# A windowed-attention, expert and full-attention kernel: the router's light pieces behind V's copy, and the second norm's order and sharing

**Profiler page.** How to read it: one execution, slowest core, us unless ns; L and a number is a source line. 1 busy time by engine, 2 the same in 40 slices (tenths; PEclk the granted TensorE clock), 3 DMA queues, 4 the chain that set the end, 5 groups by cost and what they waited for, 6 DMA issues and landing times. The chain is left out here.

```text
span 1380.4 us, 30747 instructions
## 1 busy us (share of the span) xinstructions
PE 1164.6 (84%) x9252; PEld 971.9 (70%) x9252; DVE 988.0 (72%) x3637; ACT 859.1 (62%) x2301; POOL 719.0 (52%) x739
## 2 busy tenths in 40 slices
PE   2899999999999999999928999179878887379992
PEld 2677777777777777777727999147665666269992
DVE  6677787877778787777655676638886787646674
ACT  3588878787778878778724555167544555145551
POOL 2676668686776868677433666200120312536562
PEclk9999999999999999999958999679989898689996
DMA  7999995000000000000032222300000000122225
GB/s 236 216 215 217 211 210 99 2 17 2 13 6 5 13 1 17 1 12 8 10 141 68 75 69 63 128 0 1 7 21 7 24 11 17 37 67 73 73 67 187
DMA packets 116462, 91.33 MB, mean 66 GB/s; under 512 B 8859, under 2 KB 105134, under 8 KB 116064
## 3 DMA queue, kind: packets, MB, share of 16 engines
q1 hardware_dynamic: 103360, 67.38, 21.8%
q0 software_dynamic: 9120, 16.94, 3.7%
q10 hardware_dynamic: 3840, 5.27, 1.1%
HBM read 30.08 MB, written 61.37 MB: 66 GB/s over the span
## 5 line engine op out<-in xcount | busy, mean ns | idle before, releaser
L935 ACT ACTIVATE sc<-sc,mx 128x256 f32<-128x256 f32 x512 | 253.8, 500 | 0.4 <-DVE mx L1016 0.4
L1322 POOL DMA_INDIRECT yt<-yo,xt x156 | 163.3, 1047 | 131.8 <-DVE yo L1428 102.3
L1016 DVE CUSTOM_DVE_ANT_0 sc<-ps,masks 128x256 f32<-128x256 f32 x512 | 186.4, 421 | 50.7 <-PE ps L801 50.4
L1143 POOL TENSOR_TENSOR rot<-rot,sin 128x512 f32<-128x512 f32 x128 | 163.4, 1277 | 108.9 <-DVE rot L1024 108.0
L606 POOL DMA_INDIRECT xg<-r_xw,r_slot x128 | 128.2, 1002 | 165.4 <-DVE r_slot L583 133.0
L944 ACT COPY pT<-pt 128x512 f32<-128x512 f32 x256 | 139.5, 589 | 113.3 <-PE pt L810 113.3
L1382 ACT ACTIVATE hT<-ph,b 128x256 f32<-128x256 f32 x312 | 122.5, 476 | 93.9 <-PE ph L1345 93.8
L810 PE MATMUL pt<-ident,sc 128*128 128x128 f32 x1024 | 144.1, 281 | 14.4 <-DVE V L1036 13.0
L810 PEld LDWEIGHTS pt<-ident,sc 128*128 128x128 f32 x1024 | 109.8, 141 | 60.7 <-issue 43.0
L1363 PE MATMUL py<-w2s,hT 128*128 128x128 f32 x1248 | 152.3, 275 | 0.2
L1363 PEld LDWEIGHTS py<-w2s,hT 128*128 128x128 f32 x1248 | 146.2, 192 | 0.8 <-ACT hT L1382 0.8
(11 more groups left out here) (246 smaller groups left out, 2526.6 us busy)
## 6 DMA issues: line engine op xcount, KB each, us to landing
xg<-zeros SPq DMA_DIRECT2D x76, 520.0 KB, 9.7
xt<-xg SPq DMA_DIRECT2D x78, 130.0 KB, 2.1
got<-yt SPq DMA_DIRECT2D x8, 512.0 KB, 9.1
got<-yt ACTq DMA_DIRECT2D x6, 512.0 KB, 8.8
yt<-yo,xt POOLq DMA_INDIRECT x156, 2.3
xg<-r_xw,r_slot POOLq DMA_INDIRECT x128, 2.3
w<-in_w SPq DMA_DIRECT2D x1, 2048.0 KB, 8.5
out_x<-x SPq DMA_DIRECT2D x8, 256.0 KB, 4.8
```

The lines of the kernel that those rows point to most:

```text
L935: nc.scalar.activation(sc[:, b, h, :], sc[:, b, h, :], ACT.Exp, scale=-1.0, bias=mx[:, b, h:h + 1], accum_out=ls[:, c % 2, b, h:h + 1]).th ...
L1016: nc.vector.tensor_tensor_reduce(sc[:, b, h, :], ps[:, h, (b % 2) * 2 * P:(b % 2 + 1) * 2 * P], masks[:, 0 if first else 1, :], -float(HD) ...
L1143: ch.mark(nc.gpsimd.tensor_tensor(rot[:, which, :], rot[:, which, :], s.sin[:, pos(v // CHUNKS)], ALU.mult))
L1322: nc.gpsimd.indirect_dma_start(out=s.yt, out_offset=bass.IndirectOffsetOnAxis(ap=xt[:, k, r, HID:HID + 1].bitcast(U32), axis=0), in_=yo[:, ...
```

**Starting point.**

| | before |
|---|---|
| median of three executions | 1380.97 us (1380.95 to 1381.19) |
| the profiled execution's own time | 1382.15 us |
| its span in the profile | 1380.4 us |
| PE / PEld busy | 84% / 70% |
| DVE / ACT / POOL busy | 72% / 62% / 52% |

**Task.**

```python
x = hidden                                          # (2, 2048, 128), fp32
x = x + attn_a(layernorm(x), Wq, bq, Wk, bk, Wv, bv, Wo, bo)   # 16 heads of 64, windows of 128, rope
x = x + ffn(layernorm(x), w_router, w1, b1, w2, b2)            # 8 experts, best 2 of each token
x = x + attn_b(layernorm(x), W)                                # one head of 128, full triangle
x = x + ffn(layernorm(x), w_router, w1, b1, w2, b2)

def _layernorm(x, eps=1e-5):
    m, v = mean(x), var(x)                          # over the 128 features of a token
    return (x - m) / sqrt(v + eps)

def attn_a(h):                                      # per head and block of 128 queries
    q, k, v = rope(h @ Wq.T + bq), rope(h @ Wk.T + bk), h @ Wv.T + bv
    scores = q @ [k of the block before, k].T / 8   # 128 x 256, masked to a band
    return softmax(scores) @ [v of the block before, v] @ Wo.T + bo

def ffn(h):                                         # the router
    probs = softmax(h @ w_router); w, e = top_k(probs, 2)
    return sum over the two chosen experts of w * (gelu(h @ w1[e] + b1[e]) @ w2[e] + b2[e])
```

**Change tried.** In the window stage VectorE does NORM, SUM and SLOTS after the turning of Q and the copy of V and ahead of `normalise(u - 1)`. At the head of that stage ScalarE reads the third K after the first two blocks' exponentials, and VectorE turns it after copying V's third and fourth part. In the second norm VectorE waits for the root of a span and makes that span's numbers (rstd, shift) before it takes the next span's statistics; ScalarE normalises a span before it takes the next span's root; and the last of the eight blocks is normalised on VectorE.

```diff
@@ norm_stage
         def var_ready(n):
-            return 2 * n if collect and n > 0 else n + 1
+            return 2 * n + 1 if collect else n + 1
         def shift_ready(n):
-            return min(2 * n + 3, 2 * len(SPANS))
+            return 2 * n + 2
...
-            for n in range(len(SPANS) + 1):
+            if collect:
+                for n in range(len(SPANS)):
+                    statistics(n)
+                    normalise(n)
+                dve.wait_ge(S["tp"], START + NSB - XBUF)
+                for t in range(TILES - SB_TILES, TILES):
+                    ins = nc.vector.tensor_scalar(normalised(NSB - 1)[:, t % SB_TILES, :], s.x[:, t, :],
+                                                  mean[:, t:t + 1], rstd[:, t:t + 1], ALU.subtract, ALU.mult)
+                ins.then_inc(S["var"], 1)
+            for n in range(0 if collect else len(SPANS) + 1):
...
-                if n > 0 and collect:
-                    act.wait_ge(S["var"], START + shift_ready(n - 1))
-                    for i in range(*SPANS[n - 1]):
+                if n < len(SPANS) and collect:
+                    act.wait_ge(S["var"], START + shift_ready(n))
+                    for i in range(*SPANS[n]):
+                        if i == NSB - 1:
+                            break
...
-                elif n > 0:
+                if n > 0 and not collect:
                     for i in range(*SPANS[n - 1]):
                         keep(i)
             if collect:
+                keep(NSB - 2)
                 keep(NSB - 1)
...
-                pe.wait_ge(S["xn"], START + i + 1)
+                if collect and i == NSB - 1:
+                    pe.wait_ge(S["var"], START + 2 * len(SPANS) + 1)
+                else:
+                    pe.wait_ge(S["xn"], START + i + 1)
@@ window_stage, ScalarE
-            read_k(2, pj[:, :])
             probabilities(0, 0)
             probabilities(0, 1)
+            read_k(2, pj[:, :])
@@ window_stage, VectorE
-            turn_halves(2, 1, pj[:, :])
             keep_v(2, odd)
             keep_v(3, even)
+            turn_halves(2, 1, pj[:, :])
...
-                if routed(sb, c, p, NORM):
-                    rt.normalise(dve, sb - 1)
                 if routed(sb, c, p, CHOOSE):
                     rt.choose(dve, sb - 1)
-                if routed(sb, c, p, SUM):
-                    rt.accumulate(dve, sb - 1)
-                if routed(sb, c, p, SLOTS):
-                    rt.slots(dve, sb - 1)
                 if p == 0:
                     if u + 2 < UNITS:
                         turn_halves(u + 2, 0, pj[:, :])
                     if u + 4 < UNITS:
                         keep_v(u + 4, odd)
+                    if routed(sb, c, p, NORM):
+                        rt.normalise(dve, sb - 1)
+                    if routed(sb, c, p, SUM):
+                        rt.accumulate(dve, sb - 1)
+                    if routed(sb, c, p, SLOTS):
+                        rt.slots(dve, sb - 1)
                     if u > 0:
                         normalise(u - 1)
```

**After the run.** Change in run time: +1.1%.

| | before | after |
|---|---|---|
| median | 1380.96 us (1380.45 to 1381.19, 4 runs) | 1396.34 us (1394.42 to 1397.66, 4 runs) |
| the profiled execution's own time | 1382.15 us | 1394.42 us |
| its span in the profile | 1380.4 us | 1392.7 us |
| window stage, from its first transfer to the next stage's | 29.60 to 699.33 us | 29.14 to 717.17 us |
| second norm, first fetch issued to last copy's end | 874.78 to 912.80 us | 892.24 to 926.31 us |

The ratio of after to before is 1.0111 (95% interval 1.0093 to 1.0128): the change makes the kernel slower by about 15 us. The second norm became 3.95 us shorter (38.02 to 34.07), the window stage 18.3 us longer (669.73 to 688.03).

What follows compares the result with a forecast made beforehand. TensorE was taken to bound the window stage and ScalarE the second norm's end; 8 + 2.3 (head) + 3.8 (second norm) = 14.1 us, so 1380.97 - 14.1 = 1366.9 us, between 1362.5 and 1372.0.

Steps and rivals of the forecast that it cites:

- TensorE is the limit of the window stage, and its waits for V's copy go when the copy comes first: Window stage: TensorE's idle stretches carry through; the transposes wait 13.0 us for V's copy, 3.3 of it at the head.
- VectorE reaches its normalise no earlier, and behind SUM about 0.4 us later, so 8 us are gained: Window stage: 9.7 us of waits behind router pieces should go, the out-projection may take back a little; 8 us gained.
- The strongest way to the other side: Window stage: out-projection waits for all pieces, about 4.3 us per block, in seven blocks, making 1405 us; slower overall: chance 0.02.
- The head of the stage keeps 2.3 us: Window stage's head: transposes start about 3 us sooner, but Q's next projection waits for the third K; 2.3 us kept.
- The second norm gains 3.8 us: Second norm: span 0 normalised from about 888 us, the end near 909 instead of 912.8; 3.8 us gained.

**Why the prediction was wrong.**

The forecast was 1366.9 us, 14 us faster; the kernel took 1396.3, 15 us slower. The main cause: behind V's copy the router's three pieces on VectorE (NORM normalises a block, SUM adds up the choices, SLOTS computes the places) run at the same time as GpSimd's rotation of Q and its addition of the bias, and several of their operations then last until GpSimd's instruction ends. A NORM took 3.58 us up to the normalise where it takes 1.62 with GpSimd made light, that is, with most columns of its rotation and bias left out in these units. With the same order and a light GpSimd the kernel took 1363.3 us; the same lightening of the kernel before changed nothing clear of noise (1381.24 against 1381.92).

- *TensorE is the limit of the window stage, and its waits for V's copy go when the copy comes first.* Right: of 13.0 us of such waits of the transposes none was left.
- *VectorE reaches its normalise no earlier, and behind SUM about 0.4 us later, so 8 us are gained.* This step failed. It carried each piece's duration from the old place to the new. The change does not only move the pieces past V's copy; it moves them behind the shuffle and the turning of Q, and these are what starts GpSimd's multiplication and addition. NORM's last step of the reciprocal root went from 162 to 1006 ns in the mean, its normalisations from 344 to 539, SLOTS' conversion from 171 to 830. The out-projection then waited 1.97 us at each of seven NORMs, some 0.75 us at six SUMs and 1.50 us at the last one, 21.3 us in all with the stage's end (1.50 us, as before), against 9.7 us of V's waits that were saved. With the pieces put back and the rest left as changed the kernel took 1373.8 us: the move costs 22.6 us instead of gaining 8, and with NORM alone put back it took 1379.9, so 16.4 of the 22.6 are NORM's.
- *Of NORM's 16.4 us* the longer waits make 7 x (1.97 - 0.93) = 7.3. The rest fits the clock: the granted clock was 0.50 (1.2 of 2.4 GHz) behind five of the seven waits, at 1.6 us each, 8 us. The two add up to 15.3. With NORM alone put back the clock did not fall between 134 and 614 us, and the same 9252 matmuls were busy 8.1 us less (1164.1 for 1172.2), which fits the clock's 8 us. The clock was not tried by itself: the waits and the falls went together.
- *The strongest way to the other side was that TensorE waits for the pieces ahead of the normalise; VectorE's idle time speaks against it.* That was the place where it went wrong, and the argument against it failed: with a light GpSimd, where a NORM takes as long as in the old place, the out-projection waits once in the whole stage, at its end, so the idle time does hold an undisturbed NORM; it does not hold pieces that GpSimd draws out. For SUM this is shown only with additions shorter than in the old place (165 against 395 ns).
- *The head of the stage keeps 2.3 us.* It kept more: unit 0's out-projection came 34.20 us after the stage's start instead of 37.68, so 3.5 us. The third K was turned as late as foreseen, and the projection of Q waited 1.10 us for it. The estimate counted the transposes' wait of 3.26 us and not the clock behind it: in the kernel before 0.54 was granted from 50.4 to 54.1 us, and there the eight transposes took 1.79 us, where the changed kernel's took 1.09 at 1.00.
- *The second norm gains 3.8 us.* It gained 3.95, from 38.02 to 34.07 us between the first fetch and the last copy. Both estimates together, 6.1 us, stand against 7.4 in the traces and 1381.9 - 1373.8 = 8.1 in the run with these two parts alone.

The rows of before held a hint. SUM's four additions, of 128x8 elements each, took 1.83 us, while SLOTS' conversion of that size took 0.17 for one; in the kernel with the light GpSimd four such additions took 0.76 us. The timeline of before, GpSimd beside that SUM (344.19 to 346.02 us):

```profile
343.72 1.29 POOL L1153 TENSOR_TENSOR K<-turned,rot 128x512 f32<-128x512 f32 x1
344.95 0.30 POOL L1161 COPY K<-K 128x128 f32<-128x128 f32 x1
345.18 0.63 POOL L1168 COPY V<-V 128x512 f32<-128x512 f32 x1
```

So the piece that was read as long was one that GpSimd already held up.

The Trainium skill's page "SBUF — State Buffer", section "Who interferes with whom", states a rule for this: VectorE and GpSimd share a pair of SBUF ports as an exclusive lock. A VectorE instruction with two SBUF inputs contends for it with a GpSimd instruction that reads SBUF, `copy`, `cast` and `tensor_scalar` contend where they run in a two-port mode, and the one that issues second is blocked until the first ends. The traces here agree: L105 (two SBUF inputs, 1006 ns for 162), L509 (`tensor_scalar`, 539 for 344) and L598 (a cast, 830 for 171) were held up, while the copy of V from PSUM (679 ns after, 680 before) was not. Which mode L509 and L598 ran in, and that it is these ports that they waited for, no run here shows.

**What to carry to other kernels.**

Before a piece is moved on one engine, look at what the engines beside it do at the new place, and above all at what the instructions just ahead of it start there. Here the shuffle and the turning start GpSimd, and the free stretch for NORM and SLOTS lies ahead of them. An operation that takes a multiple of what its kind and size take elsewhere (here 1.83 us for four additions against 0.76 beside a light GpSimd) may be held up; find by what before its duration goes into a sum.

**What the runs showed of the hardware.**

A GpSimd instruction of 1.28 us held a VectorE operation of 128x4 elements for 1.13 us (0.16 when alone), while GpSimd's own durations did not change; a sum over 128x64 elements beside the same kind of instruction kept its 0.22 us. And a TensorE wait of 1.97 us in a stage that is otherwise busy was followed, in five of seven cases, by a stretch at half the clock (0.50 granted, 1.2 of 2.4 GHz) that cost 1.6 us more; in the kernel before, with waits of 0.92 or 0.93 us at the same unit, the interval between two out-projections was 10.08 or 10.09 us in the blocks looked at.
